# Graph convolutions: ScalarE waits for VectorE's destination one-hots in PE's place, and PE waits for masked rows twice a supertile

## What was changed

PE no longer waits for VectorE's part of the destination one-hot (`od_ready`); ScalarE does, ahead of its Relu, so that `of_ready` stands for both parts. PE waits for the masks of the supertile before at the first and second group of a gather, not at the third, and ahead of the scatter only in the last step. VectorE counts `oht_done` once a supertile instead of after each of five one-hots, and SyncE and PE wait for that count.

```diff
@@ load of indices and source numbers (SyncE)
-                sp.wait_ge(oht_done[p - 1], PAIRS * OC if p == 3 else NSUP * NC)
+                sp.wait_ge(oht_done[p - 1], PAIRS * OC if p == 3 else NSUP)
...
-                    sp.wait_ge(oht_done[p], s * NC + NC)
+                    sp.wait_ge(oht_done[p], s + 1)
                     load_tail(p, r % 2, s + 2)
@@ window_onehots (ScalarE)
                         act.wait_ge(of_abs[p], (off + c) * OA + OA)
+                        act.wait_ge(od_ready[p], off + c + 1)
                         act.sem_inc(s_turn, 1)
                         oh = oh_f[:, bass.ds(turn, 1), 0:OA, :].rearrange("p o t n -> p (o t n)")
                         nc.scalar.activation(oh, oh, ACT.Relu, bias=ones[:, 0:1], scale=-1.0).then_inc(of_ready[p], 1)
@@ gather_tiles (PE)
-                    pe.wait_ge(oht_done[p], s * NC + NC)
+                    pe.wait_ge(oht_done[p], s + 1)
                     for g in range(3):
                         if GROUPS[b][g] == 0:
                             continue
-                        pe.wait_ge(mk_done[p], s * 3 + (g + 1))
+                        if g < 2:
+                            pe.wait_ge(mk_done[p], s * 3 + (1, 3)[g])
@@ step (PE)
                     pe.wait_ge(g_in[p][r], (i + 1) * 16 * GPS[r % 2])
-                    pe.wait_ge(mk_done[p], s * 3 + 6)
+                    if not ahead:
+                        pe.wait_ge(mk_done[p], s * 3 + 6)
                     with pe.Fori(lo, hi) as c:
...
                         pe.wait_ge(of_ready[p], off + c + 1)
-                        pe.wait_ge(od_ready[p], off + c + 1)
                         scatter_tiles(sums_of(c), lambda t: oh_f[:, bass.ds(turn, 1), t, :].rearrange("p o n -> p (o n)"), r)                            .then_inc(of_used[p], 1)
@@ tile_onehots (VectorE)
                 for c in range(NC):
-                    V.tensor_scalar(oht[:, b, c, 0:m * P], vb[:, b, 0:m * P], pid_c[:, c:c + 1], None,
-                                    ALU.is_equal).then_inc(oht_done[p], 1)
+                    ins = V.tensor_scalar(oht[:, b, c, 0:m * P], vb[:, b, 0:m * P], pid_c[:, c:c + 1], None,
+                                          ALU.is_equal)
+                ins.then_inc(oht_done[p], 1)
```

## The computation

```python
loop = jnp.arange(N, dtype=edge_index.dtype)
row = jnp.concatenate([edge_index[0], loop])
col = jnp.concatenate([edge_index[1], loop])
deg = jax.ops.segment_sum(jnp.ones_like(col, dtype=x.dtype), col, num_segments=N)
dinv = jnp.where(deg > 0, jax.lax.rsqrt(deg), 0.0)
norm = dinv[row] * dinv[col]

def gcn_conv(h, W, b):
    hw = h @ W
    msg = hw[row] * norm[:, None]
    agg = jax.ops.segment_sum(msg, col, num_segments=N)
    return agg + b
h = jnp.tanh(gcn_conv(x, W1, b1))
h = jnp.tanh(gcn_conv(h, W2, b2))
```

## The kernel as it stood

| what | us |
|---|---|
| median of 3 runs | 3982.18 |
| lowest, highest | 3972.01, 3988.82 |
| profiled execution, its own time | 3973.7 |
| its span in the trace | 3971.9 |
| PE busy in the span | 3446.6 (87%) |
| VectorE busy | 3299.7 (83%) |
| ScalarE busy | 2902.0 (73%) |
| GpSimd busy | 2804.3 (71%) |

### Its profile

One profiled execution on the slowest core, in us unless ns is written; L12 is line 12 of the kernel. 1 busy time (PEld: TensorE's weight loads), 2 busy tenths in 40 slices (PEclk: granted clock), 3 DMA queues, 4 the chain that ended last, 5 costly groups with the idle time before them and its releaser, 6 DMA issues.

```text
span 3971.9 us, 107442 instructions
## 1 busy us (share of the span) xinstructions
PE 3446.6 (87%) x29290; PEld 2897.5 (73%) x29291; DVE 3299.7 (83%) x6445; ACT 2902.0 (73%) x3881; POOL 2804.3 (71%) x2743
## 2 busy tenths in 40 slices
PE   3569999999999699999999996888886888878887
PEld 3448888888888477777777776888875777767775
DVE  6789999999999688888888887888876887777776
ACT  2149999999999599999999994555533666646665
POOL 6557777777777477777777765777734777667774
PEclk9989999999999799999999997887877999989999
DMA  6011111111111321111111111111102322222221
GB/s 82 28 16 26 24 24 24 24 24 24 24 24 24 22 31 29 31 29 31 29 31 31 30 31 26 35 36 30 31 18 30 45 43 42 37 38 43 43 42 29
DMA packets 284088, 125.43 MB, mean 32 GB/s; under 512 B 178942, under 2 KB 258770, under 8 KB 284054
## 3 DMA queue, kind: packets, MB, share of 16 engines
q1 hardware_dynamic: 186838, 89.52, 9.9%
q0 software_dynamic: 83104, 29.07, 9.2%
q10 hardware_dynamic: 14112, 6.43, 0.7%
HBM read 123.01 MB, written 1.78 MB: 31 GB/s over the span
## 4 chain that ended last, share of the span: by engine, by line
PE 36%; POOL 24%; issue 21%; DVE 11%; DVEq 4%; DMA 3%; POOLq 0%; ACT 0%; SPq 0%; ACTq 0%
POOL gb L485 17%; PE ps L795 10%; PE ps L811 10%; POOL gb L475 7%; PE ps L917 6%; PE ps L866 2%; PE ps L801 2%; PE ps L709 2%; PE ps L933 2%; DVE rest L1072 1%; DMA eat<-vtab 1%; DVE oht L1451 1%; DVE xt L1182 1%; DMA gb<-table,idx 1%; PE ps L929 1%
## 5 line engine op out<-in xcount | busy, mean ns | idle before, releaser
L485 POOL DMA_INDIRECT gb<-table,idx x1568 | 1619.0, 1033 | 555.5 <-issue 449.5
L475 POOL DMA_INDIRECT gb<-table,idx x1029 | 1068.5, 1038 | 500.7 <-issue 442.9
L795 PE MATMUL ps<-big,oh 128*128 128x290 f32 (+1 forms) x7840 | 1265.7, 309 | 1.7 <-DVE big L1222 1.7
L795 PEld LDWEIGHTS ps<-big,oh 128*128 128x128 f32 x7840 | 1072.3, 191 | 124.2 <-DVE big L1222 2.2
L811 PE MATMUL ps<-w,ht 128*128 128x320 f32 x3136 | 1008.0, 444 | 111.6 <-DVE xt L1182 109.9
L586 ACT ACTIVATE oh<-iota_f,src_n 128x640 fp32r<-128x640 f32 x1372 | 1024.6, 815 | 0.0
L589 ACT ACTIVATE oh<-oh,ones 128x2560 fp32r<-128x2560 f32 (+1 forms) x392 | 849.3, 2167 | 12.8
L811 PEld LDWEIGHTS ps<-w,ht 128*128 128x128 f32 x3136 | 557.3, 191 | 371.8 <-DVE xt L1182 179.4
L1182 DVE TENSOR_TENSOR xt<-ps,gb 128x640 f32<-128x640 f32 x784 | 643.5, 821 | 77.3 <-PE ps L811 25.4
L675 ACT ACTIVATE rest<-rest,dst_f x1220 | 383.0, 389 | 318.0 <-PE ps L933 265.2
L1190 DVE TENSOR_REDUCE msg<-xt 128x80 f32<-128x1280 f32 (+1 forms) x392 | 580.9, 1482 | 0.0
(11 more groups left out here) (228 smaller groups left out, 2924.1 us busy)
## 6 DMA issues: line engine op xcount, KB each, us to landing
gb<-table,idx POOLq DMA_INDIRECT x2597, 2.4
eat<-in_eat SPq DMA_DIRECT2D x196, 192.0 KB, 2.5
eat<-vtab SPq DMA_DIRECT2D x98, 160.0 KB
eat<-vtab SPq DMA_DIRECT2D x49, 288.0 KB
eat<-vtab SPq DMA_DIRECT2D x98, 128.0 KB
rest<-in_edge_attr ACTq DMA_DIRECT2D x98, 64.0 KB, 1.9
idx<-in_src SPq DMA_DIRECT2D x245, 4.0 KB
idx<-in_dst SPq DMA_DIRECT2D x196, 4.0 KB, 1.6
```

Source lines behind the costliest of these rows:

```text
L475: nc.gpsimd.indirect_dma_start(out=(gb if p == 2 else gr)[:, b, t, 0:tabw[p]], out_offset=None, in_=tabs[p], in_offset=bass.IndirectOffset ...
L485: nc.gpsimd.indirect_dma_start(out=gb[:, b, t, 0:tabw[p]], out_offset=None, in_=tabs[p], in_offset=bass.IndirectOffsetOnAxis(ap=idx[:, b, ...
L795: mm = nc.tensor.matmul(out, oh5[:, b, t, c * P:(c + 1) * P], big[:, b, t, 0:W], start=False, stop=False, skip_group_check=True)
```

## Expected

The prediction took GpSimd's fetches to bound one-block supertiles, and PE and VectorE waiting for each other to bound mostly two-block ones. About 8 us gained and 2 us lost gave 3976 us, 8 times in 10 between 3954 and 3997.

## Measured

New time over old: 0.9964, so close to no change.

| | before | after |
|---|---|---|
| median, us | 3982.18 | 3967.68 |
| lowest, highest, us | 3972.01, 3992.32 | 3959.57, 3976.01 |
| runs | 13 | 13 |
| after / before | | 0.9964 (95% interval 0.9953 to 0.9975) |
| span of the profiled execution, us | 3971.9 | 3963.6 |

The kernel is 0.36% faster, 14.5 us between the medians. The two profiled executions differ by 8.3 us; the stages ahead of the convolutions took 2 us more in the second, so the convolutions themselves took about 10 us less.

The account below looks back on a forecast made before the run.

Parts of the forecast that it names:

- Direction and size of the whole: Whole kernel: 3976 us expected; faster by over 0.5% 0.20, within 0.5% 0.65, slower by over 0.5% 0.15.
- The rival forecast of 4003 us: ScalarE late at most two-block supertiles and tighter steps, 0.3 us over some 80 steps, 24 us; slower by over 0.5%: 0.15.
- What the dropped waits are worth: Ahead of PE's scatter: fewer semaphore waits shorten 44.5 us of issue time by a tenth, PE gains 4 to 5 us.
- Where the gain arises: Mostly two-block supertiles, where PE and VectorE wait for each other and the turn of PE's inner loop is open time.
- GpSimd's pace as a floor: One-block supertiles: GpSimd fetches without a pause, 3.5 fetches take about 4.37 us, which the change leaves alone.
- Relu behind VectorE's one-hot, 2 us: ScalarE's Relu takes some 0.95 of 1.7 us slack; its lost lead costs tenths of a microsecond in some two-block supertiles.
- Fewer counts on VectorE: Four fewer counts a supertile on VectorE may give some us more, only where GpSimd does not set the pace.
- The sum of 8 us: Convolutions: about 8 us gained in all from fewer PE waits and fewer VectorE counts, ahead of 2 us lost.

## Review

### Why the prediction's time held, and which of its steps did not

The main cause: ahead of a scatter PE waited for the masks of the supertile, and for VectorE's one-hot, and each of these waits came with an instruction that PE's sequencer, which works off its stream, had to get through before the scatter could start. Without one of them, that passage is 0.1 us shorter, whichever of the two is dropped, and without both it is 0.2 us (medians of the time from the start of a gather of 20 matmuls to the scatter's first 80-column matmul: 2.57 us before, 2.46 with the mask wait dropped, 2.47 with the one-hot's, 2.39 after). The mask wait alone, dropped once a supertile, took the kernel to 3968.22 us from 3980.66 (ratio 0.9969, interval 0.9957 to 0.9981), which can't be told from the whole change (0.9964). Two waits that were met long before, added at the same place, cost 14.3 us by the ratio (1.0036), though they hold back nothing.

The traces show why one instruction counts. Behind the matmuls of a gather, PE's sequencer goes through a chain of control instructions for the scatter: the load of the block bounds, register work, waits. In the median, one starts 0.06 us after the one before it has ended. The load starts 0.34 us after the first matmul of a gather of 20, the last matmul of that gather 1.96 us after it, and the chain lasts longer: the first 80-column matmul starts 2.20 us after the load before, 2.08 with the mask wait dropped, 2.04 after the change and 2.31 with the two added waits. In most cases the chain up to there has 14 or 15 instructions before, 13 or 14 with either wait dropped, 12 or 13 after, and 15 or 16 with the two added waits, which together are one instruction. The one-hot's wait is an instruction of 51 ns, and the next starts 0.106 us after its start; with the mask's wait goes a register instruction at its line, mostly of 32 ns, and there it is 0.093 us to the next start. In the Trainium skill, the page Perfetto Trace Analysis, section Sequencer Loop, has the sequencer push an engine's instructions to a queue and carry out control instructions itself, which agrees with the 0.1 us that a passage gained with one instruction less.

- **Direction and size of the whole: held, helped by the range.** Forecast were 3976 us, between 3954 and 3997, with no change over 0.5% as the likeliest; measured were 3967.68 us, 0.36% less than before. The forecast gain of 6 us is less than half of the 14.5 measured, and the range would have held no change at all as well. The rival forecast of 4003 us does not follow from its terms: 24 us on 3982 are 4006, less the 8 us gained 3998.
- **What the dropped waits are worth: too small.** The prediction took a tenth off the 44.5 us of idle time that the trace shows as issue ahead of the scatter, 4 to 5 us. (It counted two dropped mask waits a supertile; a gather of 20 has no third group, so it is one and a half, and the trace has 290 fewer instructions for them.) But PE's time for waits and register work between a gather and its scatter is hardly in that idle time: it hides in the span of matmuls that count as busy. Of the median passage behind a gather of 20 at the full clock, all 2.56 us count as busy before, and all 2.36 after; PE's busy time fell by 22 us after the change, with the same matmuls. Taken from PE's starts, one wait is 0.1 us, so 196 supertiles have 20 us at stake for the mask wait alone; 12 us of them came through. In the Trainium skill, the page Perfetto Trace Analysis says in its section on the tensor engine's instructions that the end of a matmul is computed from the instruction's size and not observed; the trace agrees, as gather matmuls start 0.10 us apart and each counts as 0.27 us.
- **Where the gain arises: wrong.** The prediction looked for it mostly at supertiles with two blocks, in the turn of PE's loop between them. Those took 6.17 us in the mean before and 6.21 after; the ones with a single block went from 4.20 to 4.12 us. Either part alone did shorten both kinds (6.06 and 4.16 us with the mask wait dropped, 6.13 and 4.16 with the one-hot's wait moved), but not through the turn: the 48 turns took 47 us before, 48 and 49 with the parts, and 55 after the change. It got shorter only where Relu was ready: after the change the bound of its fastest quarter was 0.91 us, 0.97 before, but its mean 1.14, 0.99 before.
- **GpSimd's pace as a floor: held over a stretch, not for each supertile with one block.** Those took 4.20 us, less than the 4.37 that the prediction gave their fetches, and still got shorter, to 4.12. Over a stretch, supertiles 21 to 51 took 133.5 and 135.0 us in the two convolutions before, 135.3 and 133.7 after: at 105 fetches of about 1.25 us each, 131 us, there was little to be had. In supertiles 51 to 81, which took 143.8 and 142.7 us, fetches started 1.34 and 1.33 us apart in the mean, with a median of 1.25: there GpSimd was held up in part. After the change the stretch took 136.7 and 135.9 us and the mean was 1.28; over both convolutions GpSimd waited for PE for 23.9 us, 33.6 before.
- **Relu behind VectorE's one-hot, 2 us: the sum fits, the way did not.** The wait added on ScalarE alone, with PE's kept, cost 1.2 us (ratio 1.0003, interval 0.9992 to 1.0014). After the change, though, PE waits for Relu 73 times, 67.7 us, where all its waits ahead of the scatter came to 56.0 us before and to 79.3 after; supertiles 81 to 98, with the most blocks, got slower by 1.2 and 0.9 us. The wait moved from PE to Relu is still a net gain, 7 us (0.9982).
- **Fewer counts on VectorE: not settled.** The sum of 8 us left about 3 for them. With them alone the kernel took 0.9993 of its time before, with an interval (0.9983 to 1.0004) that holds no change.

The parts taken alone come to 12 us (the mask wait) and 7 us (the wait moved to Relu), 19 together, and the whole change to 14.5; with intervals of some 5 us on either side of each, that gap is not clear of noise. Nor do all passages get 0.2 us shorter: of those behind a gather of 20, a quarter took 2.77 us or more before and 3.11 or more after, and all 192 passages together took 568 us before and 554 after. That GpSimd's floor and Relu's late turns take the rest fits the supertiles in which time was gained and lost, but it was not tried by itself.

### What to carry to other kernels

Where an engine's stream passes from one stage to the next through a table load, registers, waits and a loop, count the waits there, and drop those that another wait already implies; an engine with time to spare can take one over. Price them by the starts of the matmuls on both sides and by the control instructions between, not by the idle time, which leaves most of it out. Then ask which other engine's pace the stage will run into: here the median passage got 0.2 us shorter, which over 192 passages would be 38 us, and the kernel gained 14.5, in the one stretch where GpSimd's fetches left room.

### What the hardware showed that was not expected

A wait on PE that is met long before still costs: about 0.1 us of passage for one instruction more or less in a supertile (2.46, 2.57 and 2.67 us from the start of a gather of 20 to the first 80-column matmul of the scatter, with one less, as before, and with one more). It need not be a wait instruction: with the wait for masks a register instruction went, and two added waits came to one instruction. And PE's busy time is no measure of matmul work: with the same matmuls it was 3446.6 us before and 3424.5 after the change.
